# Attention in a fused block: half-array score products, sequences written out, weighing in pieces, stacks filled through DRAM

**Profile.** One profiled execution on the slowest core, in us unless ns is written; L12 is line 12 of the kernel. 1 busy time (PEld: TensorE's weight loads), 2 busy tenths in 40 slices (PEclk: granted clock), 3 DMA queues, 4 the chain that ended last, 5 costly groups with the idle time before them and its releaser, 6 DMA issues. The chain is left out here.

```text
span 2713.4 us, 50793 instructions
## 1 busy us (share of the span) xinstructions
PE 2259.9 (83%) x14828; PEld 1676.6 (62%) x14828; DVE 1959.7 (72%) x5225; ACT 1442.1 (53%) x2918; POOL 1277.1 (47%) x1094
## 2 busy tenths in 40 slices
PE   6568998899999997768997999569998789979990
PEld 5535555555555554657776777457777667768870
DVE  6666676667676765769886777368888698867775
ACT  4204455455554553657774666344544578656660
POOL 3352131222123212535874556457776277845671
PEclk8758999999999988889898999789999889989995
DMA  2022212212221222430114666311000111347756
GB/s 68 15 31 40 28 26 36 38 25 31 36 33 26 37 32 38 154 116 19 42 46 166 234 229 232 119 32 31 23 23 0 36 34 46 123 165 239 242 201 186
DMA packets 140590, 222.37 MB, mean 82 GB/s; under 512 B 21326, under 2 KB 100992, under 8 KB 129883
## 3 DMA queue, kind: packets, MB, share of 16 engines
q1 hardware_dynamic: 122203, 185.46, 25.4%
q0 software_dynamic: 18176, 34.14, 3.7%
HBM read 136.75 MB, written 57.32 MB: 72 GB/s over the span
## 5 line engine op out<-in xcount | busy, mean ns | idle before, releaser
L955 DVE TENSOR_REDUCE attn_rowmax<-psum 128x1 f32<-128x512 f32 (+3 forms) x748 | 457.3, 637 | 258.2 <-PE psum L796 255.1
L740 ACT ACTIVATE attn_probs<-psum 128x512 f32<-128x512 f32 (+1 forms) x704 | 384.9, 560 | 460.0 <-PE psum L859 449.8
L794 PE MATMUL psum<-attn_ks,attn_qs 72*128 72x512 bf16 (+3 forms) x1088 | 311.8, 322 | 32.8 <-DVE attn_rowmax L955 25.9
L857 PE MATMUL psum<-attn_qs,attn_ks 75*128 75x512 bf16 (+3 forms) x1024 | 288.1, 313 | 31.7 <-issue 19.3
L796 PE MATMUL psum<-attn_mask_qk,attn_ident_b 128*128 128x128 bf16 x1088 | 223.0, 230 | 0.0
L1293 POOL DMA_INDIRECT experts_answers<-ffn1a_y_rows,ffn1a_out_row x156 | 163.7, 1049 | 120.9 <-ACT ffn1a_y_rows L1363 80.8
L655 POOL TENSOR_TENSOR attn_rstd<-attn_var_eps,minus_half 128x4 f32<-128x4 f32 x18 | 18.3, 1018 | 422.5 <-DVE attn_var_eps L932 422.5
L1293 POOL DMA_INDIRECT experts_answers<-ffn1b_y_rows,ffn1b_out_row x156 | 163.9, 1051 | 111.5 <-ACT ffn1b_y_rows L1363 71.2
L859 PE MATMUL psum<-attn_mask_kq,attn_ident_b 128*128 128x128 bf16 x1024 | 205.1, 225 | 0.0
L794 PEld LDWEIGHTS psum<-attn_ks,attn_qs 72*128 72x128 bf16 x1088 | 111.9, 103 | 134.4 <-DVE attn_rowmax L955 83.0
L1661 DVE TENSOR_TENSOR ffn1a_hl<-ffn1a_h,ffn1a_hh 128x1024 fp32r<-128x1024 f32 x142 | 174.0, 1225 | 10.9 <-issue 0.4
(11 more groups left out here) (425 smaller groups left out, 6423.6 us busy)
## 6 DMA issues: line engine op xcount, KB each, us to landing
ffn1a_w_ring<-experts_packed SPq DMA_DIRECT2D x39, 1026.5 KB, 5.1
ffn1b_w_ring<-experts_packed SPq DMA_DIRECT2D x39, 1026.5 KB, 5.1
attn_qs<-attn_qparts SPq DMA_DIRECT2D x216, 64.0 KB
attn_ks<-attn_kparts SPq DMA_DIRECT2D x216, 64.0 KB
ffn1a_x_in<-experts_slots SPq DMA_DIRECT2D x39, 264.0 KB, 4.9
ffn1b_x_in<-experts_slots SPq DMA_DIRECT2D x39, 264.0 KB, 4.7
gla_answers<-experts_answers SPq DMA_DIRECT2D x32, 256.0 KB, 3.1
ffn1b_h<-experts_answers SPq DMA_DIRECT2D x16, 512.0 KB, 5.8
```

What stands on the lines that cost most here:

```text
L740: act.activation(probs[:, slot_of(j), 0:n], ps_exp[j % 2][:, 0:n], ACT.Exp, scale=SCALE).then_inc(exp_ready, 1)
L794: pe.matmul(out, qs[k][0:K_QK, 4 * g + hh, qt * P:(qt + 1) * P], ks[k][0:K_QK, 4 * g + hh, 0:n_keys], start=True, stop=False)
L857: pe.matmul(out, ks[k][:, 4 * g + hh, kt * P:(kt + 1) * P], qs[k][:, 4 * g + hh, kt * P:N], start=True, stop=False)
L955: dve.tensor_reduce(rowmax[:, NT - 1 - w, h:h + len(heads)], score_bank(n, j)[:, 0:len(heads) * width_of(w)].rearrange("p (a c) -> p a c", ...
```

**Starting point.**

| what | value |
| --- | --- |
| time, median of 3 runs | 2714.25 us (2706.84 to 2715.39) |
| profiled execution | 2715.44 us; span 2713.4 us, granted clock 0.908 |
| PE / PEld busy over the span | 2259.9 us (83%) / 1676.6 us (62%) |
| DVE / ACT / POOL busy over the span | 1959.7 (72%) / 1442.1 (53%) / 1277.1 us (47%) |
| row maxima (DVE, line 955) | 748 instructions, 457.3 us, 637 ns each |
| exponentials (ACT, line 740) | 704 instructions, 384.9 us, 560 ns each |
| score products / their masks (PE, lines 794 / 796) | 1088 each, 322 / 230 ns each |
| exponent products / their masks (PE, lines 857 / 859) | 1024 each, 313 / 225 ns each |
| weighing (PE, line 874), 400 to 1000 us | 1440 matmuls, 128 to a sequence |
| waits of line 857 on "issue", 400 to 1000 us | 16.5 us in 6 waits, the longest 3.4 us |
| stack copies (SP) | 216 + 216 transfers of 64.0 KB |

**Reference program.**

```python
x = x + 0.5 * _L0_ffn_ref(_layernorm(x), ...)
x = x + _L0_attn_ref(_layernorm(x), W_qkv, W_o)
x = x + 0.5 * _L0_ffn_ref(_layernorm(x), ...)
x = x + 0.5 * _L1_ffn_ref(_layernorm(x), ...)
x = x + _L1_attn_ref(_layernorm(x), ...)
x = x + 0.5 * _L1_ffn_ref(_layernorm(x), ...)

def _L0_attn_ref(x, W_qkv, W_o):
    Q, K, V = split(einsum('bsi,oi->bso', x, W_qkv))     # 16 heads of 8
    Q, K = apply_rope(Q), apply_rope(K)
    scores = einsum('bhqd,bhkd->bhqk', Q, K) / sqrt(8)
    scores = where(causal, scores, -inf)
    attn = softmax(scores, axis=-1)
    out = einsum('bhqk,bhkd->bhqd', attn, V)
    return einsum('bsi,oi->bso', out, W_o)
```

**Change tried.** Products contract over 48 rows (51 with the maxima) instead of 72 (75). Even heads lie in partitions 0 to 63, odd heads in 64 to 127, and a unit's exponent products use one half and its score products the other (`SCORES` is `FILLS` with neighbours swapped). A mask is added in two steps of 64 columns, each by a matmul of 64 rows for all heads of the unit. TensorE's order in a unit is exponent products, score products, then the four masks in turn, and its 16 sequences are written out, without a loop. A half of a sequence is 22 units; the weighing of four heads is split into three pieces put at units 6, 10, 13 and 17, 21, 23 of a half, and the ring of probabilities has 22 slots, as before. Q's and K's parts are written to DRAM by 3 transfers each, with the repeats, and read into the stacks by 8. The order of heads in the weights, tables and maxima follows.

```diff
-    PAIRS = ((0, 0), (0, 1), (1, 0), (0, 2), (2, 0), (1, 1))
-    K_QK = 72
+    RUNS = ((0, 0, 3), (1, 3, 2), (2, 5, 1))
+    TERMS = 6
+    K_QK = TERMS * DH
     K_ALL = K_QK + 3
 
-    FILLS = [(w, (h,)) for w in range(2) for h in range(4)] + [(2, (0, 1)), (2, (2, 3)), (3, (0, 1, 2, 3))]
+    ROWS = P // 2
...
+    side_of = lambda h: h % 2
+    FILLS = ([(w, (h,)) for w in range(2) for h in range(4)] + [(2, (0, 2)), (2, (1, 3)), (3, (0, 2, 4, 6)), (3, (1, 3, 5, 7))]
+             + [(w, (h,)) for w in range(2) for h in range(4, 8)] + [(2, (4, 6)), (2, (5, 7))])
+    SCORES = [FILLS[l ^ 1] for l in range(len(FILLS))]
+    RING = len(FILLS)
+    UNITS = 2 * RING
+    W_AT = ((6, 10, 13), (17, 21, 23))
+    W_TILES = ((0,), (1,), (2, 3))
+    W_FILLS = ((4, 8, 12), (16, 20, 22))
+    WIDE = 10
     width_of = lambda w: (NT - w) * P
-    HALF = H // 2
-    RING = len(FILLS)
...
+
+    E_MAXIMA, E_LAST_O, E_TOKENS, E_OUT, E_TURN, E_Q, E_K, E_V, E_HALF = 2, 4, 7, 9, 11, 13, 16, 20, 25
+    A_TOKENS, A_TURN, A_V = 8, 12, 22
+    V_MAXIMA, V_LAST_O, V_NORM, V_OUT, V_Q, V_K, V_HALF, V_HALF_READ = 3, 5, 6, 10, 14, 17, 22, 26
+    E_O, A_O, V_O = (21, 30, 41), (15, 25, 37), (23, 32, 43)
...
-        mask_qk = sb("mask_qk", [P, P], BF16)
-        mask_kq = sb("mask_kq", [P, P], BF16)
+        mask_qk = sb("mask_qk", [P, 2, P + ROWS], BF16)
+        mask_kq = sb("mask_kq", [P, 2, P + ROWS], BF16)
...
+        spread = nc.dram_tensor(f"{name}_spread", (2, 2, TERMS, 2, 2, DH, HALF // 2, N), BF16, kind="Internal").ap()
         parts = [sb("qparts", [P, 3, N], BF16), sb("kparts", [P, 3, N], BF16)]
         v_new = sb("v_new", [P, NT, P])
-        qs = [sb(f"qs{k}", [K_ALL, H, N], BF16) for k in range(2)]
-        ks = [sb(f"ks{k}", [K_ALL, H, N], BF16) for k in range(2)]
+        qs = [sb(f"qs{k}", [P, H // 2, N], BF16) for k in range(2)]
+        ks = [sb(f"ks{k}", [P, H // 2, N], BF16) for k in range(2)]
...
-        probs = sb("probs", [P, 2 * RING, N])
+        probs = sb("probs", [P, RING, N])
...
+            def write(side, k, count):
+
+                sp.wait_ge(rot_used, count * 2 + (side - 1))
+                for q_part, at, n in RUNS:
+                    to = spread[k, side, at:at + n].rearrange("n f r d a c -> (f r d a) n c")
+                    if side == 0:
+                        of = along(parts[0][:, q_part, :], 1, n)
+                    else:
+                        of = parts[1][:, 0:n, :]
+                    sp.dma_start(to, of).then_inc(parts_out[side], 16)
+
             def stack(f, k, count):
 
-                sp.wait_ge(parts_ready, count)
+                if not isinstance(count, int) or count > 1:
+                    sp.wait_ge(stack_in[f], (count - 1) * (16 * BLOCKS))
                 for side, stacks in enumerate((qs, ks)):
-                    for n, pair in enumerate(PAIRS):
-                        sp.dma_start(stacks[k][n * DH:(n + 1) * DH, f * HALF:(f + 1) * HALF, :],
-                                     parts[side][f * P // 2:(f + 1) * P // 2, pair[side], :]).then_inc(stack_in[f], 16)
+                    sp.wait_ge(parts_out[side], count * PARTS)
+                    for r in range(2):
+                        sp.dma_start(stacks[k][r * ROWS:r * ROWS + K_QK, f * HALF // 2:(f + 1) * HALF // 2, :],
+                                     spread[k, side, :, f, r].rearrange("n d a c -> n d (a c)")).then_inc(stack_in[f], 16)
...
+            for k in range(2):
+                for side in range(2):
+                    write(side, k, k + 1)
+                sp.wait_ge(stacks_set[k], 4)
+                stack(0, k, k + 1)
+                if k == 1:
+                    maxima(0, 0, 0)
+                stack(1, k, k + 1)
             with sp.Fori(0, BODIES) as i:
                 for k in range(2):
-                    maxima(1, k, i * 2 + k)
+                    s = i * 2 + k
+                    maxima(1, k, s)
+                    write(0, k, s + 3)
+                    maxima(0, 1 - k, s + 1)
+                    write(1, k, s + 3)
                     for f in range(2):
-                        sp.wait_ge(exp_psum, (i * 2 + k) * UNITS + (f + 1) * UNITS // 2)
-                        stack(f, k, i * 2 + (k + 3))
-                        if f == 0:
-                            maxima(0, 1 - k, i * 2 + (k + 1))
+                        sp.wait_ge(exp_psum, s * UNITS + (f + 1) * UNITS // 2)
+                        stack(f, k, s + 3)
...
-                    if side == 0 and copied is not None:
-                        for f in range(2):
-                            pool.wait_ge(stack_in[f], copied * (16 * BLOCKS))
+                    if copied is not None:
+                        pool.wait_ge(parts_out[side], copied * PARTS)
...
-                            act.wait_ge(pv_done, s * GROUPS + (g + 1))
-                        act.activation(probs[:, slot_of(j), 0:n], ps_exp[j % 2][:, 0:n], ACT.Exp,
+                            act.wait_ge(pv_done, s * GROUPS + (2 * f + 1))
+                        if j % RING == WIDE:
+                            act.wait_ge(pv_done, s * GROUPS + (2 * f + 2))
+                        act.activation(probs[:, j % RING, 0:n], ps_exp[j % 2][:, 0:n], ACT.Exp,
...
-            def score(k, n, j):
-
-                g, (w, heads) = j // RING, FILLS[j % RING]
-                qt, n_keys = NT - 1 - w, width_of(w)
+            def products(out, stationary, moving, k, rows, fill, base, tile_of, spread_of):
+
+                w, heads = fill
+                n, r = width_of(w), side_of(heads[0])
+                for a, hh in enumerate(heads):
+                    at = (base + hh) // 2
+                    last = pe.matmul(out[:, a * n:(a + 1) * n], stationary[k][r * ROWS:r * ROWS + rows, at, tile_of(w)],
+                                     moving[k][r * ROWS:r * ROWS + rows, at, spread_of(w)], start=(a == 0), stop=False)
+
+            def mask(out, table, fill, part, at):
+
+                w, heads = fill
+                n, r = width_of(w), side_of(heads[0])
+                tile = out[:, 0:len(heads) * n].rearrange("p (a c) -> p a c", c=n)[:, :, at:at + ROWS]
+                rows = slice(r * ROWS, (r + 1) * ROWS)
+                return pe.matmul(tile, table[rows, part, 0:P], along(table[rows, part, P:P + ROWS], 1, len(heads)),
+                                 start=False, stop=(part == 1))
+
+            last_tile = lambda w: slice((NT - 1 - w) * P, (NT - w) * P)
+            first_keys = lambda w: slice(0, width_of(w))
+            own_tile = lambda w: slice(w * P, (w + 1) * P)
+            later = lambda w: slice(w * P, N)
+
+            def score_free(n, j):
+
                 if not is_first(n):
                     pe.wait_ge(max_read, n * UNITS + (j + 1))
                 elif j >= 4:
                     pe.wait_ge(max_read, j - 1)
-                if j % (UNITS // 2) == 0:
-                    pe.wait_ge(stack_in[2 * j // UNITS], n * (16 * BLOCKS) + 16 * BLOCKS)
...
+                if j % RING == 0:
+                    pe.wait_ge(stack_in[j // RING], n * (16 * BLOCKS) + 16 * BLOCKS)
+
+            def score_products(k, n, j):
+
+                products(score_bank(n, j), qs, ks, k, K_QK, SCORES[j % RING], HALF * (j // RING), last_tile, first_keys)
+
+            def score_mask(n, j, part):
+
+                fill = SCORES[j % RING]
+                last = mask(score_bank(n, j), mask_qk, fill, part, width_of(fill[0]) - P + part * ROWS)
+                if part == 1:
+                    last.then_inc(score_psum, 1)
...
-            with pe.Fori(0, BODIES) as i:
-                for k in range(2):
...
+            for s in range(NB):
+                k = s % 2
+
+                def exponent_free(j):
+
+                    pe.wait_ge(exp_ready, s * UNITS + (j + 1))
+                    if j % RING == 0:
+                        pe.wait_ge(m_in[j // RING], s * 32 + 32)
+
+                def exponent_products(j):
+
+                    products(ps_exp[j % 2], ks, qs, k, K_ALL, FILLS[j % RING], HALF * (j // RING), own_tile, later)
+
+                def exponent_mask(j, part):
+
+                    last = mask(ps_exp[j % 2], mask_kq, FILLS[j % RING], part, part * ROWS)
+                    if part == 1:
+                        last.then_inc(exp_psum, 1)
+
+                def weigh(of_s, g, piece):
+
+                    f, of = g // 2, g % 2
+                    pe.wait_ge(exp_ready, of_s * UNITS + (2 + f * RING + W_FILLS[of][piece]))
+                    if piece == 0:
+                        if g == 0:
+                            pe.wait_ge(v_ready, of_s + 1)
+                        pe.wait_ge(o_read, of_s * 4 + (g + 1))
+                    for kt in W_TILES[piece]:
                         n = width_of(kt)
-                        pe.wait_ge(exp_ready, s * UNITS + (j + 1))
-                        if j % (UNITS // 2) == 0:
...
+                        fills = {h: (l, a * n) for l, (w, heads) in enumerate(FILLS) if w == kt
```

(105 more changed lines are left out.)

119 lines of the change are left out of this document (24 added, 95 removed).

**Predicted.** TensorE, the fullest engine, was taken as the limit, with VectorE's 37 us a sequence as floor afterwards. From 53.3 to 45 to 46 us, 7.8 us x 16 = 125 us, plus a few us from stack fills, gave 2585 us, range 2500 to 2690.

**Effect.** Run time went down by 0.59%.

| | before | after |
| --- | --- | --- |
| time, median of 9 runs each | 2708.24 us (2696.75 to 2715.39) | 2692.22 us (2685.05 to 2699.28) |
| ratio, 95% interval | | 0.9941 [0.9922, 0.9959] |
| profiled execution's span, granted clock | 2713.4 us, 0.908 | 2692.8 us, 0.891 |

The account below looks back on a forecast made before the run.

Parts of the forecast that it names:

- the forecast's terms: TensorE in attention, per sequence: products fall from about 17 to about 10 us, masks stay near 7 us.
- weighing in pieces: Attention stage: splitting the weighing of four heads lets VectorE's row maxima go on; no separate size given.
- The forecast's 45 to 46 us: Expected time of one attention sequence after the change, against about 53.3 us before.
- The step that failed: Attention: VectorE sets a 37 us floor; its moments, rotations and splits still block two banks, giving 45 to 46 us.
- The strongest counter-argument: Attention: low clock for much of the stage, or no overlap and dearer masks; 56 us a sequence, about 2755 us; slower 0.12.
- Writing out the sequences: TensorE's attention loop: written-out sequences save about 1.4 us each; loop ends cost 2.75 us at each second sequence.
- Ahead of the loop "a few us": Before the attention loop: smaller fills of the stacks save a few us more.
- The trips by way of DRAM: Attention stage transfers through DRAM: claimed to have half a sequence of slack.

**Why the forecast was wrong.**

The forecast was 2585 us, and the time is 2692 us, with an interval that shows a small gain. The direction was right, the size was off by a factor of nearly eight.

**The main cause.** TensorE's products and masks became 9.6 us a sequence cheaper, where the forecast's terms (products from about 17 to about 10 us, masks near 7 us both times) gave 7 us; the masks were sized too small, at 10.9 us before and 9.6 us after. But 9.1 us were given back inside TensorE's own order: 4.0 us of new waiting, most of it for VectorE, and 5.1 us in the weighing and the other work. Of these 5.1 us about 2.4 us are the price of weighing in pieces and of changes between half-array and other shapes at the full clock; the rest is the low clock, which over the whole sequence cost 4.8 us instead of 1.8 us. So a sequence took 52.9 us instead of 53.4 us. The waits and the clock were tested by removing them. With the split of the row maxima four units later on VectorE, away from GpSimd's work, the kernel took 2647.5 us. With K's projection later too, and a DMA issue put ahead of another, it took 2623.3 us. With a few needless matmuls where TensorE still waited, the granted clock was 1.00 throughout and it took 2605.5 us, 46.8 us a sequence. The forecast's 45 to 46 us was thus near what the half arrays reached, and 87 us of the missing 107 us came back by moving work around the change and filling waits.

**The step that failed** is the one that let VectorE set the sequence: weighing in pieces was to let its row maxima go on, so that its 37 us of work, and 8 to 9 us in which its moments, rotations and splits block the two banks, made 45 to 46 us. VectorE's work was as forecast (about 70 of every 100 us, 37 us a sequence), but the blocking was sized too small: TensorE's waits for VectorE rose from 2.2 to 5.9 us a sequence, and the clock that fell behind them, the shape changes and the pieces' starts had no term in the sum at all. TensorE works in order, with two banks for either kind of unit: whatever holds VectorE longer than two banks last holds the products, the exponentials and the weighing as well. VectorE's split of the maxima held it 2.4 us in one sequence and 3.4 us in the next, with instructions of 0.87 to 1.05 us that take 0.18 or 0.19 us elsewhere. In the kernel before it held VectorE 2.4 us each time, and the slower TensorE never waited more than 0.6 us for a row maximum: moving that split in the old kernel, its loop written out, brought nothing (2694.1 us against 2683.2 us without), in the new one 45 us.

**What was left out of the sum.** A change of shape costs TensorE time. With the old kernel's products cut to 48 and 51 rows, each step between them and a full-array mask cost 0.10 us at the full clock (0.16 us instead of 0.06 from a mask to the next product). The new order makes such changes at 12 places a sequence beside the weighing: four transposes took 0.58 us to the next product instead of 0.44 us. At a clock of 1.00 that is 1.4 us a sequence in the work other than the weighing. The weighing itself lost nothing by the new shapes (2.29 us for four heads in one run, with and without half arrays), but its three pieces take 2.57 us, over 1 us a sequence.

**The strongest counter-argument** was right in kind and priced as all or nothing. It named the low clock for much of the stage, half-array products that do not overlap, and dearer masks, and put 2755 us on them together. The overlap worked and the masks became cheaper; the low clock came to 21% of the windows of 2 us instead of 8%, behind waits. How far it can go is shown by taking the side-by-side work away: with both products of a unit in the same half the kernel took 3077.8 us, at 0.60 granted while TensorE was busy 476 of 500 us. With products of 48 and 51 rows in the old kernel's order (3393.9 us) it was granted 0.63 over 170 us in which TensorE waited nowhere. The Trainium skill's page TensorE: Matmul & The Clock Gate, section What's actually happening, has the clock follow how busy TensorE has recently been. The dips behind waits agree with it; these two runs were low while TensorE was busy, and there the measurement decides.

**The parts that came as forecast, or better.** Writing out the sequences was put at 1.4 us each; alone, in the old kernel, it gave 2.0 us each and 2683.2 us, at least as much as the whole change. The weighing in pieces is worth its place: put back into one run, the kernel took 2712.7 us. Ahead of the loop "a few us" were 13. The trips by way of DRAM had slack in the change as it was made: TensorE waited for none of them. They lost it when the split of the maxima was moved later; TensorE then waited about 2.5 us a sequence for the stack of K, and mending the issue order made a sequence 0.9 us shorter.

**What is left open.** VectorE's pace is still in the way: with its row maxima over the first 64 columns only, the change took 46.1 us a sequence and 2571.4 us without any other repair. Whether the old kernel would gain from the other moves and from needless matmuls was not tried, so the 60 us by which the half arrays lead (2623.3 us against 2683.2 us) compare three moves with none. Why half-array work is granted the low clock while TensorE is busy, by the rows left empty or by the steps between shapes, was not separated; 13 rows of zeros more in the exponent products of the change made no difference (2696.4 us, clock 0.89). That GpSimd's instructions stretch VectorE's casts rests on their common ends and on the casts' return to 0.18 us once GpSimd is done, in the old kernel as in the new; no run moved GpSimd alone. It has no exception: of 394 such casts in ten traces, 400 to 900 us, the 110 that began during a GpSimd instruction took 0.63 to 1.01 us, the others 0.18 us.

**What to carry to other kernels.**

When an engine that works in order is made faster, look for what used to hide behind it: the longest single stretch of the engine it hands banks to, in units of banks, and not only that engine's sum, says how much of the gain stays. Count the changes of matmul shape a new order makes, and price them from a row. And test a compound change part by part: here the plainest part, a loop written out, was worth at least as much as all of it, and the rest showed a lead, of 60 us, only after three things around it had been moved.

**What the runs showed of the hardware.**

- Needless matmuls in a wait can pay: 18 a sequence, 1.8 us of work, went with a granted clock in the loop of 1.00 instead of 0.95 and took 1.7 us off a sequence.
- Leaving empty rows out of a contraction can cost much: from 72 and 75 rows to 48 and 51 the kernel before took 3393.9 us instead of 2712.0 us, with a change of shape at every mask and a granted clock of 0.64 in the loop, 0.63 over 170 us in which TensorE waited nowhere.
- A step between a product of 48 or 51 rows and a mask of 128 rows cost 0.10 us at the full clock (0.27 instead of 0.17 us, 0.16 instead of 0.06 us).
- A VectorE cast of 128x32 from SBUF to SBUF took 0.18 us, or 0.63 to 1.01 us when a GpSimd instruction was already running, ending within 0.05 us of it: so in all 110 such casts of ten traces, and in none of the 284 others.
